# A selective scan with GpSimd, ScalarE and TensorE in a new order, and all of its inputs made by diagonals

## What was changed

All inputs of states 1 to 15 are made with diagonals, in four groups; the second group is made right after the first, before C is loaded, and the third and fourth in halves between the products with C. ScalarE's scaled products (states 9, 14, 15) and TensorE's transposes of them go. y is accumulated four states behind the inputs, not three. The last two rounding steps of piece 6 on GpSimd go behind the scan, and z's first gate steps ahead of the first product. On ScalarE the square of the centred keys goes later, and the logarithm and exponential of their mean squares behind the scan, with four magnitudes; TensorE's mean squares go behind the input of state 15; VectorE multiplies the keys by their scale after xn, and only the gate product that uses bank 6, now the second, waits for that. The two small FFN scales are made by GpSimd at the start, and the D x term is added to y with the last state.

```diff
...
-DIAG_G = (1, 2, 3, 4), (5, 6, 7, 8), (10, 11, 12, 13)
-DIAG = DIAG_G[0] + DIAG_G[1] + DIAG_G[2]
-SCALED = tuple(n for n in range(1, NS) if n not in DIAG)
+DIAG_G = (1, 2, 3, 4), (5, 6, 7, 8), (9, 10, 11, 12), (13, 14, 15)
...
 C_FIRST = 5
-YLAG = 3
+YLAG = 4
...
 SEMS = """zero xi cv0 conv ctanh u u_ps wc dt_pre bt_ps c_ps bt
- zstat zvar zrstd zshift zhat zexp zln zsig zg sp_abs sp_mask sp_t sp_ln sp_sq sp_cub dt du duT_ps duT diag scaled_a bT_sb b0 dbu0 c_row c_dram dbu dA h p p_last ud yacc
+ zstat zvar zrstd zshift zhat zexp zln zsig zg sp_abs sp_mask sp_t sp_ln sp_sq sp_cub dt du duT_ps duT diag bT_sb b0 dbu0 c_row c_dram dbu dA h p p_last ud yacc
...
-            return (0, 6, 2, 1, 3, 7, 8, 4, 5).index(piece) + 1
+            return (0, 2, 6, 1, 3, 7, 8, 4, 5).index(piece) + 1
...
-        def scaled_du(n):
-            return (sp[:, 0], sp[:, 1], sp[:, 2])[SCALED.index(n)]
...
         VB = 0, 4
-        GU = 6, 2, 1, 3, 7, 5
+        GU = 2, 6, 1, 3, 7, 5
...
                 g.tensor_scalar(halfD[:, :], vec[:, V_D:V_D + 2], 0.5, None, ALU.mult).then_inc(sem["small"], 1)
+                g.tensor_scalar(halfgs[:, :], vec[:, V_GS:V_GS + MF], 0.5, None, ALU.mult).then_inc(sem["small"], 1)
+                g.wait_ge(sem["small"], 2)
+                g.tensor_tensor(gsu[:, :], halfgs[:, :], vec[:, V_US:V_US + MF], ALU.mult).then_inc(sem["small"], 1)
...
                 diagonals(0)
+                diagonals(1)
...
                 yield T["y"]
+                rounding_step(6, 1)
+                rounding_step(6, 2)
...
+            def diagonal_half(i, t):
+                n0, n1 = DIAG_G[i][0], DIAG_G[i][-1] + 1
+                one = ident.rearrange("p (a c) -> p a c", a=1).to_broadcast([P, n1 - n0, P])
+                b = bt[:, t, n0:n1].rearrange("p (n a) -> p n a", a=1).to_broadcast([P, n1 - n0, P])
+                g.tensor_tensor(diag[:, t, n0:n1, :], one, b, ALU.mult).then_inc(sem["diag"], 1)
...
                 loaded(g, "small")
-                n, d0 = DIAG_G[i], DIAG.index(DIAG_G[i][0])
                 for t in range(T2):
-                    one = ident.rearrange("p (a c) -> p a c", a=1).to_broadcast([P, 4, P])
-                    b = bt[:, t, n[0]:n[3] + 1].rearrange("p (n a) -> p n a", a=1).to_broadcast([P, 4, P])
-                    g.tensor_tensor(diag[:, t, d0:d0 + 4, :], one, b, ALU.mult).then_inc(sem["diag"], 1)
+                    diagonal_half(i, t)
...
             def later_diagonals():
-                for i, n in ((1, 0.5), (2, 4.5)):
-                    yield T["scan"] + T["d"] * n + 1
-                    diagonals(i)
+                for i, n in ((2, 2.2), (3, 6.2)):
+                    for t in range(T2):
+                        yield T["scan"] + T["d"] * (n + t) + 1
+                        diagonal_half(i, t)
...
             def gate_of_z():
-                yield T["scan"] + T["d"] * 1.5
+                yield T["scan"] + 0.9
...
                 g.tensor_tensor(zn[:, :], zr[:, :], zmv[:, :, 0], ALU.mult).then_inc(sem["zshift"], 1)
-                yield T["scan"] + T["d"] * 8
+                yield T["scan"] + T["d"] * 8.2 + 1
...
                     g.tensor_scalar(zh[:, e, :], xzs[:, e, L - OWN:], zmv[:, e, 0:1], zr[:, e:e + 1], ALU.subtract, ALU.mult).then_inc(sem["zhat"], 1)
-                yield T["scan"] + T["d"] * 11
+                yield T["scan"] + T["d"] * 10.2 + 1
...
             def pieces():
-                for step in range(3):
-                    yield T["scan"] + T["d"] * (7.4 + 1.5 * step) + 1
-                    rounding_step(6, step)
+                yield T["scan"] + T["d"] * 12.2 + 1
+                rounding_step(6, 0)
...
                     decays(n)
-                    if n + 3 in SCALED:
-                        scaled(n + 3)
...
-                yield T["y"] + 1
...
+                yield T["y"] + 2
...
                 magnitude(5)
-                a.wait_ge(sem["scaled"], 1)
+                a.wait_ge(sem["small"], 2)
...
-            def scaled(n):
-                a.wait_ge(sem["duT"], 2)
-                for t in range(T2):
-                    a.activation(scaled_du(n)[:, t, :], duT[:, t, :], ACT.Copy, scale=bt[:, t, n:n + 1]).then_inc(sem["scaled_a"], 1)
...
                 yield at(6.3)
-                magnitude(6)
-                yield at(7.5)
...
                 magnitude(2)
-                yield at(15.3)
+                yield at(10.3)
+                magnitude(6)
+                yield at(NS + 0.6)
...
+                a.wait_ge(sem["kln"], 1)
...
                 magnitude(3)
+                yield at(NS + 0.9)
...
             def constants():
-                yield T["scan"] + T["d"] * 8
-                scale(halfgs[:, :], vec[:, V_GS:V_GS + MF], 0.5)
+                yield T["scan"] + T["d"] * NS - 0.9
...
                 a.activation(bqr[:, :], ps[:, KC, 0:D], ACT.Copy, scale=1.0 / P).then_inc(sem["bqr"], 1)
-                yield T["scan"] + T["d"] * 6.8
+                yield T["scan"] + T["d"] * 12.8
...
                 a.activation(flat(ksq[:, :, :]), ps[:, KB, :], ACT.Square).then_inc(sem["ksq"], 1)
-                yield T["scan"] + T["d"] * 11.1
+                yield T["scan"] + T["d"] * (NS + 0.3) - 0.9
...
                 a.activation(flat(kr[:, :, :]), ps[:, KC, :], ACT.Ln, bias=con[:, K_QK:K_QK + 1]).then_inc(sem["kln"], 1)
-                yield T["scan"] + T["d"] * 12.1
+                yield T["scan"] + T["d"] * (NS + 0.8) - 0.9
...
                 v.tensor_tensor(pb[:, n % 3], hb[:, n % 3, :, L - OWN:], c, ALU.mult).then_inc(sem["p_last"], 1)
-                v.wait_ge(sem["krstd"], 1)
-                v.tensor_tensor(flat(khat[:, :, :]), ps[:, KB, :], flat(kr[:, :, :]), ALU.mult).then_inc(sem["khat"], 1)
...
                 rounded(3)
-                v.wait_ge(sem["small"], 2)
+                v.wait_ge(sem["small"], 3)
...
                 v.tensor_tensor(xn[:, :, :], ps[:, X1C[0]:X1C[1] + 1:2, 0:P], rr[:, :].rearrange("p (a c) -> p a c", a=1).to_broadcast([P, K2, P]), ALU.mult).then_inc(sem["xn"], 1)
+                v.wait_ge(sem["krstd"], 1)
+                v.tensor_tensor(flat(khat[:, :, :]), ps[:, KB, :], flat(kr[:, :, :]), ALU.mult).then_inc(sem["khat"], 1)
...
                     hidden(m)
-                v.wait_ge(sem["scaled"], 2)
+                v.wait_ge(sem["scaled"], 1)
...
                 copied(X2C, x2s, "x2s", "x2c", "sq2")
-                v.wait_ge(sem["scaled"], 3)
+                v.wait_ge(sem["scaled"], 2)
...
                 v.tensor_scalar(r_half[:, :], r3[:, :], 0.5, None, ALU.mult).then_inc(sem["r_half"], 1)
-                v.wait_ge(sem["scaled"], 5)
+                v.wait_ge(sem["scaled"], 4)
...
-            def constants():
-                yield T["scan"] + T["d"] * 12 + 0.1
-                v.wait_ge(sem["scaled"], 1)
-                v.tensor_tensor(gsu[:, :], halfgs[:, :], vec[:, V_US:V_US + MF], ALU.mult).then_inc(sem["small"], 1)
...
-            together(main(), pieces(), gate_of_z(), constants(), keys())
+            together(main(), pieces(), gate_of_z(), keys())
...
                     if n < NS:
-                        if n in SCALED:
-                            pe.wait_ge(sem["scaled_a"], 2 * SCALED.index(n) + 2)
-                        else:
-                            pe.wait_ge(sem["diag"], 2 * (DIAG.index(n) // 4) + 2)
+                        pe.wait_ge(sem["diag"], 2 * ((n - 1) // 4) + 2)
...
                                 to = ps[:, input_bank(n), e * L + t * P:e * L + t * P + P]
-                                if n in DIAG:
-                                    mm = pe.matmul(to, duT[:, t, e * P:e * P + P], diag[:, t, DIAG.index(n), :], start=True, stop=True)
-                                else:
-                                    mm = pe.transpose(to, scaled_du(n)[:, t, e * P:e * P + P], ident)
+                                mm = pe.matmul(to, duT[:, t, e * P:e * P + P], diag[:, t, n, :], start=True, stop=True)
...
                             pe.matmul(ps[:, VB[1], 0:D], kin[:, 2, :], wkvd[:, D:], start=True, stop=True).then_inc(sem["v_ps"], 1)
-                        if k == 9:
+                        if k == NS - 1:
...
-                pe.wait_ge(sem["khat"], 1)
...
                 for m in range(MF):
+                    if GU[m] == KB:
+                        pe.wait_ge(sem["khat"], 1)
...
                 mm.then_inc(sem["bq_ps"], 1)
-                yield T["scan"] + T["d"] * 9
+                yield T["scan"] + T["d"] * 14.5
```

## The program it belongs to

```python
# x (4, 256, 256), ctx (4, 256, 128); d_inner 256, d_state 16
def mamba(ctx, z):                      # L0_xattn
    x = silu(causal_conv4(ctx @ in_proj.T) + conv_b)
    dt_low, Bm, Cm = split(x_proj @ x)                   # 8, 16, 16
    dt = softplus(dt_proj @ dt_low + dt_b); A = -exp(A_log)
    state = state * exp(dt * A) + (dt * x) * Bm          # over 256 positions, 16 states
    y = sum_n(state * Cm) + D * x
    return y * silu(z)
x = x + tanh(g0) * mamba(ctx, layernorm(x))
x = x + tanh(f0) * ffn(layernorm(x))      # weights rounded to fp8 e4m3, 256 -> 768 -> 256
x = x + tanh(g1) * attention(layernorm(x), ctx)   # 16 heads of 16, q and k normalised by head
x = x + tanh(f1) * moe(layernorm(x))      # 8 experts, top 2, and 2 shared
```

## The kernel as it stood

| what | value |
|---|---|
| time, median of 3 runs | 111.12 us (110.69 to 111.88) |
| time of the profiled execution | 110.2 us |
| its span, slowest core (core 3) | 108.3 us; the eight cores 105.2 to 108.3 |
| mean granted TensorE clock of the cores | 1.000 on five, 0.984 on cores 1, 3 and 5 |
| busy over the span: PE, DVE, ACT, POOL | 87%, 59%, 56%, 44% |
| 21.9 to 45.3 us: PE, DVE, ACT, POOL busy | 20.20, 18.59, 19.85, 21.80 of 23.40 us |
| 22.7 to 47.2 us: PE busy, granted clock | 21.44 of 24.50 us, 1.00 |
| 51.4 to 58.7 us (gate and up): PE busy, granted clock | 7.26 of 7.30 us, 0.77 |
| first and last start of a whole-row scan (L738) | 20.94 us, about 44.5 us |
| last accumulation of y (L1009) ends | about 47.2 us |
| gated y (L752), mean square (L912), xn (L758) | 47.36, 49.37, 50.91 us |
| TensorE's idle time ahead of gate and up | 1.36 us |
| keys' affine steps on GpSimd (L379, L380) end; scores (L1070) begin | 58.6 us; 68.8 us |

### Profiler output for the unedited kernel

One profiled execution on the slowest core, in us unless ns is written; L12 is line 12 of the kernel. 1 busy time (PEld: TensorE's weight loads), 2 busy tenths in 40 slices (PEclk: granted clock), 3 DMA queues, 4 the chain that ended last, 5 costly groups with the idle time before them and its releaser, 6 DMA issues.

```text
span 108.3 us, 1970 instructions; the slowest of 8 cores (105.2 to 108.3 us)
## 1 busy us (share of the span) xinstructions
PE 94.5 (87%) x728; PEld 78.8 (73%) x728; DVE 63.7 (59%) x133; ACT 60.3 (56%) x146; POOL 48.1 (44%) x65
## 2 busy tenths in 40 slices
PE   5999998894999796993999879938899999999990
PEld 4877586764997685892999869926798866676870
DVE  1019588993776799978587320595184268824301
ACT  1337899994499999508756343402976133515310
POOL 8101998089987999899996000340000010000000
PEclk9999999999999999999589999999999999999999
DMA  2979914799999999610000000000000000000001
GB/s 27 306 161 316 318 42 70 244 297 282 326 308 323 307 295 364 257 70 5 0 0 0 0 6 0 0 0 0 6 6 0 0 0 0 0 0 0 0 0 48
DMA packets 3080, 11.87 MB, mean 110 GB/s; under 512 B 488, under 2 KB 1016, under 8 KB 2688
## 3 DMA queue, kind: packets, MB, share of 16 engines
q1 hardware_dynamic: 2768, 11.41, 35.0%
q10 hardware_dynamic: 304, 0.35, 1.0%
HBM read 11.62 MB, written 0.14 MB: 109 GB/s over the span
## 4 chain that ended last, share of the span: by engine, by line
PE 57%; POOL 15%; issue 8%; DMA 7%; DVE 7%; ACT 4%; POOLq 0%; DVEq 0%
PE ps L1163 11%; PE ps L1022 7%; PE ps L1153 6%; POOL pb L364 5%; DMA csb<-c_rows 5%; PE ps L898 5%; PE ps L1103 3%; POOL diag L399 3%; PE ps L1009 2%; PE ps L1035 2%; DVE cv L686 2%; PE ps L1091 2%; PE ps L1110 2%; PE ps L1060 2%; POOL zh L416 1%
## 5 line engine op out<-in xcount | busy, mean ns | idle before, releaser
L738 DVE TENSOR_TENSOR_SCAN hb<-dA,ps 128x512 f32<-128x512 f32 x15 | 17.7, 1208 | 4.8 <-POOL pb L364 2.6
L989 PEld LDWEIGHTS ps<-diag,duT 128*128 128x128 f32 x96 | 12.1, 192 | 2.0 <-issue 0.7
L364 POOL TENSOR_TENSOR pb<-hb,csb 128x256 f32<-128x256 f32 x15 | 10.7, 730 | 4.9 <-DMA csb<-c_rows 3.4
L572 ACT ACTIVATE dA<-dt_sb,negA 128x255 f32<-128x255 f32 x30 | 12.8, 499 | 0.1
L989 PE MATMUL ps<-diag,duT 128*128 128x128 f32 x96 | 12.4, 276 | 0.5 <-ACT duT L576 0.5
L1009 PE MATMUL ps<-pb,cst 128*128 128x256 f32 x32 | 9.8, 398 | 3.2 <-POOL pb L364 3.2
L1163 PE MATMUL ps<-w13s,bT 128*128 128x352 f32 x40 | 12.6, 461 | 0.0
L1163 PEld LDWEIGHTS ps<-w13s,bT 128*128 128x128 f32 x40 | 7.4, 190 | 3.4
L560 ACT ACTIVATE raw_gu<-ps,r_half 128x176 f32<-128x176 f32 x10 | 4.1, 407 | 8.3 <-PE ps L1163 8.3
L328 POOL TENSOR_SCALAR mags<-mags 128x512 f32<-128x512 f32 x4 | 5.9, 1487 | 5.6 <-ACT mags L605 5.6
L1022 PE MATMUL ps<-xn,raw_gu 128*128 128x128 f32 x48 | 7.2, 325 | 1.4 <-issue 1.4
(11 more groups left out here) (230 smaller groups left out, 208.1 us busy)
## 6 DMA issues: line engine op xcount, KB each, us to landing
w13s<-in_w SPq DMA_DIRECT2D x2, 1760.0 KB, 20.4
w2s<-in_w SPq DMA_DIRECT2D x1, 1792.0 KB, 28.3
raw_gu<-in_w_gu SPq DMA_DIRECT2D x3, 512.0 KB, 10.9
raw_dn<-in_w_dn SPq DMA_DIRECT2D x1, 768.0 KB, 12.5
csb<-c_rows SPq DMA_DIRECT2D x1, 704.0 KB, 8.2
wo<-in_w_o SPq DMA_DIRECT2D x1, 512.0 KB, 12.2
con<-in_cons SPq DMA_DIRECT2D x1, 406.0 KB, 9.6
csb<-c_rows SPq DMA_DIRECT2D x1, 320.0 KB, 5.9
```

The lines of the kernel that those rows point to most:

```text
L364: g.tensor_tensor(pb[:, n % 3], hb[:, n % 3, :, L - OWN:], c, ALU.mult).then_inc(sem["p"], 1)
L572: a.activation(dA[:, n % 3, e, 1:L], dt_sb[:, e, 1:L], ACT.Exp, scale=negA[:, e, n:n + 1]).then_inc(sem["dA"], 1)
L738: v.tensor_tensor_scan(flat(hb[:, n % 3]), flat(dA[:, n % 3]), ps[:, input_bank(n), :], 0.0, ALU.mult, ALU.add).then_inc(sem["h"], 1)
L989: mm = pe.matmul(to, duT[:, t, e * P:e * P + P], diag[:, t, DIAG.index(n), :], start=True, stop=True)
```

## On the chip

Run time went down by 4.1%.

| | before | after |
|---|---|---|
| time, median | 110.91 us (110.52 to 111.88) | 106.77 us (105.96 to 108.59) |
| ratio, 95% interval | | 0.959 (0.947 to 0.971) |
| profiled execution: time, span of the slowest core | 110.2, 108.3 us | 107.37, 105.1 us |
| scan stage of that core | 27.44 us | 24.30 us |

Some executions of every kernel are slow, with one half of the cores longer at a lower clock or a time over 1.5% above the fastest of the same kernel; the ratios leave them out and the medians of the time do not. From here on a core's span is cut in three: the start, up to TensorE's first input product of the scan; the *scan stage*, from there to its first product of the centring behind the scan (L1014 before, L1002 after); and the tail.

The account below looks back on a forecast made before the run. GpSimd's products held TensorE up in the scan; relieved, TensorE becomes the bound. Gains of 0.9 + 3.1 + 0.4 less 1.3 make 3.1 us, less 0.6 for remaining waits 2.5 us: 108.6 us, range 107.5 to 110.4.

Parts of the forecast that it names:

- GpSimd's load: Scan: 2.0 us of diagonals and 2.5 us of rounding leave, about 1.5 us are added; GpSimd has some 3 us less.
- TensorE becomes the bound: Scan: with GpSimd relieved TensorE limits; VectorE's scans keep up, 1.14 us a state against TensorE's 1.32.
- The sum of the stage: Scan on TensorE: 0.9 + 3.1 + 0.4 - 1.3 = 3.1 us gained, cut to 2.5 us for waits that stay.
- the 0.6 us taken off it: Scan: allowance for waits that stay, lowering the forecast gain from 3.1 to 2.5 us.
- 0.9 us (y four states behind): Scan: YLAG of 4 puts state 4's input into the time before the first product, 0.9 us less after 22.7.
- 3.1 us (TensorE's idle time): Scan: TensorE, waiting for GpSimd's products, idles 3.1 us of 24.5; up to all of it can go.
- 0.4 us (its idle time ahead of the first product with C): Scan: TensorE's idle time ahead of 22.7 us, 0.4 us, can go.
- 1.3 us (three more states by diagonals): Scan: TensorE pays 0.89 us a state by diagonals against 0.44 transposed; three states cost 1.3 us more.
- The clock's drop: Behind the scan: TensorE's clock, 0.77 granted from 51.4 us, should stay, as 1.4 us of idle time ahead stays.
- The rival: Behind the scan: ScalarE's crowd or the keys' product delays the FFN beyond the gain, 112.5 us; slower by over 1%: 0.05.

Follow-up runs that it names:

- the three moves: Kernel before with second diagonals before C, two piece 6 rounding steps behind the scan, piece 6's magnitude after state 10's slot: 107.12 us against 110.60, ratio 0.973.

## Looking back

### Why the prediction was wrong in size, and what made the gain

The main cause of the measured 4.1 us is that in the scan TensorE no longer waits for anything: from its first input product to the centring behind the scan the changed kernel takes 24.30 us on every core, against 25.6 to 28.5 us before (median 27.45). Two things had held it up, and both had to go.

- **GpSimd's load, forecast and right.** The prediction said that GpSimd loses the second group of diagonals (2.04 us) to its idle time before C, and two rounding steps (2.5 us) to the time behind the scan. With both put back and all else as changed, the stage took 28.2 us and the kernel 111.59 us, against 110.13 us of the kernel before measured beside it.
- **ScalarE's wait for a load, missed.** The prediction laid TensorE's idle time to GpSimd alone and said that with GpSimd relieved TensorE becomes the bound. This is the step that failed. The moves of GpSimd alone, in the kernel before, gave 0.7% (ratio 0.993), with stages from 24.64 to 28.31 us (median 25.74; some 1.6 us of the longest are the fallen clock). What remained was ScalarE's magnitude of a piece of the down weights, ordered ahead of the decays of the next state; it waited up to 3.02 us for the load, and behind it VectorE's scan waited 2.61 us, GpSimd 2.83 us and TensorE 2.03 us. With that magnitude taken later as well the kernel before came to 107.12 us (0.973); with it alone put back into the changed kernel the time was 110.02 us (0.999 of before), and each core's stage grew with ScalarE's wait, from 24.30 us without one to 26.15 us with 2.91 us. The row "1.43 us for the load of the down weights" stood in ScalarE's timeline before the change and was not used. The diff moved that magnitude from the place ahead of piece 2's to four states later, and the prediction did not name it. That all of TensorE's waits went, as its sum had it, was luck in so far: GpSimd's relief alone would have left some.
- **The sum of the stage, right in its total by luck; the 0.6 us taken off it, wrong.** The prediction added 0.9 us (y four states behind), 3.1 us (TensorE's idle time) and 0.4 us (its idle time ahead of the first product with C), less 1.3 us (three more states by diagonals), to 3.1 us, and took off 0.6 us for waits that stay. The profiled core's stage fell by 27.44 - 24.30 = 3.14 us, and no wait stayed. But two terms were off and cancelled. The idle time was sized too small: without waits the stage is 24.30 us, of which 1.3 us are new work, so the work before was about 23.0 us and 4.5 us were lost to waits, where the sum has 3.1 + 0.4 = 3.5 us. (In the rows a group of eight passes lasts 1.05 us and the next instruction starts 0.89 us behind it, so idle time read between rows is less than the time lost.) And the 0.9 us for the lag was no gain beside the idle time: the input that goes ahead of the first product with C is still TensorE's work, and that product, with one of the keys (0.87 us) now ahead of it too, started 4.54 us behind the stage's start after, 3.11 us before. What the lag does is take a wait away: with y three states behind instead of four, TensorE had one wait of 0.59 us and the stage was 25.15 us, 0.85 us longer.
- **One core's gain taken for the chip's.** The time is that of the slowest core of each execution. Before, which core that is depended on when C and the down weights landed and where the clock fell. The stage of core 2 fell by 28.53 - 24.30 = 4.2 us, more than that of the profiled core. Over the 19 executions of the kernel before and the 3 of the changed one that the ratios rest on, the cores at full clock had a median span of 106.2 us before and 103.1 us after, 3.1 us less, as the sum has it; the slowest cores 108.2 us and 104.4 us, 3.8 us less. So of the 1.6 us by which the forecast was short, 0.6 us are the term taken off and some 0.7 us the slowest core.
- **The clock's drop, said to stay, came less often.** The prediction kept the drop behind the scan because the idle time of 1.36 us ahead of the gate and up products stays; it became 1.31 us, and a core on which the clock drops still has a tail of 61.2 us against 59.6. But, over the same executions, the mean clock was below 0.99 on 76 of 152 core executions of the kernel before, and on 2 of 24 of the changed one. With GpSimd's moves undone it was 10 of 16, with those moves alone 23 of 56, with the magnitude early again 10 of 40, with y three states behind 8 of 32, with the three moves in the kernel before 4 of 32, and with only the diagonals late again 2 of 16. So by and large the drop comes more often where TensorE loses more time to waits in the scan; that these waits cause it is not shown, and why it comes on one core and not on another with the same stage is open. The Trainium skill, "TensorE: Matmul & The Clock Gate", in the part on the HAM clock gate, has two levels, 1.2 and 2.4 GHz, set by how busy TensorE has recently been; the traces agree on the two levels: with GpSimd's moves undone the granted clock of one core was 0.50 from 41.0 to 42.7 us, and eight passes took 1.71 us there where they take 0.89 us.
- **The rival** (ScalarE's crowd behind the scan, or the keys' product ahead of the second gate product, delays the FFN) did not happen: from the first centring product to the first gate product 4.39 us became 4.34 us.

What the rest of the change is worth: with the three moves alone, and y still three states behind and three states transposed, the median stage was 24.20 us, against 24.30 us with everything. TensorE's own work is about 23.0 us there, so the three moves leave 1.2 us lost to waits; the rest of the change takes these away and adds 1.3 us of work, eight passes instead of four (0.89 against 0.44 us) for each of three states. What it does bring is evenness, 24.30 us on each core against 24.18 to 24.74. The times, 0.973 (0.964 to 0.982) and 0.959 (0.947 to 0.971) of before, have intervals that overlap, so a gain beyond the three moves is not shown. The magnitude's move alone in the kernel before was not tried, so how the 3.1 us would be shared between the two causes in another order is open; GpSimd's two without the magnitude's gave 0.7%, and with the magnitude's and all else but GpSimd's two the kernel was no faster than before (111.59 against 110.13 us).

### What to carry to other kernels

When an engine that works in a fixed order has an instruction that waits for a load, everything behind it in that order waits too; ask of each such instruction whether the load has landed on the latest core, and set it behind that: here a magnitude taken four states earlier, ahead of that landing, took the whole gain in time away again. Follow the releaser of a wait one engine further: a wait "for GpSimd" was a wait for VectorE, for ScalarE and at last for a load. Where the metric is the slowest core, look at the stage on all cores first; where cores run the same program, a spread between them points to something that differs outside it, here the landing of two loads and the clock. And read the time that TensorE loses from start to start: a wait with 0.59 us of idle time in its row cost 0.85 us.

### What the runs showed of the hardware

- The same load, put on its queue at 15.9 to 17.2 us, landed between 24.4 and 29.8 us on the eight cores of one execution. The Trainium skill, "DMA: Bandwidth & Descriptors", in the section on issuing engines not being separate DMA queues, says that all loads of a core run on the same 16 DMA engines and interleave; here these were 99% busy at 327 GB/s from 22.7 to 43.9 us on core 4. That alone does not tell the cores apart. What does go with the landing is what a core's engines moved from 17 to 22 us: 341 to 364 GB/s on the three cores that had the load by 24.8 us, 275 GB/s on the one that had it at 25.7 us, and 123 to 216 GB/s on the four that had it at 28.3 us or later. Why they moved less there is open.
- With GpSimd's moves undone TensorE's granted clock fell to 0.50, 1.2 GHz, inside the scan behind an idle time of 1.91 us (a group of eight passes 1.71 us instead of 0.89 us), on four of eight cores; behind the same idle time on the other four it stayed at full speed. With GpSimd's moves alone it fell so on one core, behind 2.03 us.
- Ahead of the gate and up products TensorE is idle for 1.31 us on all eight cores of the changed kernel. On one the granted clock fell behind it (0.77 over the products, the tail 61.2 us); on the other seven it did not, and the tail is 59.5 to 59.6 us.
